# Mixtures of experts in one stage: gate and up products beside the router's chain, the experts' weights spread in four row tiles

## Chip, cores and metric

The kernel is one program on one core of a Trainium2 chip. The metric is the device time of one launch in microseconds, lower is better; the median of repeated runs is compared. All arithmetic spoken of here is float32.

## What is computed

The reference is a small transformer of four layers over `x` of shape (2, 512, 128), so 1024 tokens of width 128. Five of its blocks are mixtures of 8 experts with the best 2 taken per token. Four of them (`L1_cond`, `L2_cond`, `L2_cond2`, `L3_cond`) have this form, with `m = 64` hidden units per expert and a shared expert of 128:

```python
logits = (x @ wt.T + repeat(g @ wg.T, s)) / 2
scores = softmax(logits)                          # 8 experts
topk_w, topk_idx = top_k(scores, 2); topk_w /= topk_w.sum(-1) + 1e-20
gp = leaky(einsum('th,ehm->etm', x, w_gate))      # leaky(v) = v if v >= 0 else 0.01 v
up = einsum('th,ehm->etm', x, w_up)
y_all = einsum('etm,emh->eth', gp * up, w_down)
y = sum over the two chosen experts of topk_w * y_all
y = y + leaky(x @ sw_gate) * (x @ sw_up) @ sw_down
```

The fifth (`L0_ffn`) has 128 hidden units per expert, `silu` in place of `leaky`, no shared expert, and it moves the weight of an expert that is nobody's first choice to the most similar one that is (a similarity matrix of 8 by 8, threshold 0.7).

## The kernel before

The program is a row of stages. Each `Stage` opens a block in which every engine (TensorE `pe`, VectorE `dve`, ScalarE `act`, GpSimd `pool`, the DMA queue of SyncE `sp`) gets its own list of instructions, ordered by hand; waits on semaphores tie the lists together. A block ends when all five engines have come to its end. When a stage is left, GpSimd clears the stage's semaphores one by one; this falls at the head of GpSimd's list for the next stage. The activations stand in columns: 128 features on the partitions, 1024 tokens along the free dimension, in two halves of `N` = 512. `keep_busy` issues products on TensorE whose result nobody reads. A product of float32 stands in the trace as two records.

The stages that the change touches are named `l0f` (the fifth form) and `l1c`, `l2c`, `l2b`, `l3c` (the four alike). Each is made of two stages, one after the other:

- `route` (names `l1c_r_...`): 8 fillers on TensorE, then the logits of 8 token tiles (L1357, and L1359 for the `cond` term), then a chain of small VectorE instructions (softmax, two times `first_maximum`, the normalised weights, L1409 to L1434), each waiting for the one before it. Meanwhile TensorE runs 30 more fillers (L1374; none in `l0f`). Then 8 transposes (L1377) bring the weights to 8 partitions by 1024 tokens, and VectorE copies them to `cT` (L1463). In `l0f` the rerouting follows the chain and adds a product and a second copy. All weights of the experts are loaded by SyncE during this stage.
- `gated_experts` (names `l1c_x_...`): GpSimd makes `sel`, the 0/1 matrix of 8 rows that spreads a weight over an expert's hidden units (L1496, L1499), and TensorE waits for it. Then come the steps, one for each chunk of 128 hidden units and half of the tokens: 10 in the four stages alike (2 of the shared expert, 8 of the experts), 16 in `l0f`. In a step TensorE makes the gate product `psG` (L1518), the up product `psU` (L1521), the spread `psB` = `sel`.T @ `cT` with 8 rows (L1523), and the down product of the step before, accumulated in `psY` (L1509). ScalarE brings `psG` to SBUF (L1537), VectorE makes the leaky maximum (L1548), the product with `psU` (L1554) and the product with `psB` (L1558). At the end both halves of `psY` go to `Z` (L1539, L1563).

## Time and profile before

| | us |
|---|---|
| median of 3 runs | 2493.23 |
| range of the runs | 2487.9 to 2496.56 |
| time of the profiled execution | 2479.69 |
| span of the profiled execution | 2477.9 |
| TensorE busy over the span | 2091.5 (84%) |
| VectorE busy | 1292.7 (52%) |
| ScalarE busy | 947.5 (38%) |
| GpSimd busy | 230.3 (9%) |
| mean granted TensorE clock | 0.91 of full speed |

The profiled execution took 1.8 us more than its span. The profile's granted clock (`PEclk`) is 1.00 at 2.4 GHz and 0.50 at 1.2 GHz. Busy shares are averages over some forty stages that run one after the other.

### The profile page before, as it was taken

Reading aid. Unit: us, or ns where it says so; the run is one execution under the profiler, and the core shown is the slowest. Engines: PE = TensorE matmul, PEld = TensorE weight load, DVE = VectorE, ACT = ScalarE, POOL = GpSimd, SP = SyncE. Lnnn points to the kernel's source line nnn. Section 1 sums busy time; section 2 is a strip of 40 time slices with the busy share of each in tenths; the row PEclk is TensorE's granted clock in tenths of the full one; section 3 lists DMA queues with packets and bytes.
Section 4 is the critical chain, followed back from the end, with each engine's and each line's share of the span. In section 5 each row is a group of like instructions: output and inputs, shape, how many; then the busy total and the mean of one; then the engine's idle time right before and its main releaser. Section 6 shows DMA issues by size and latency. Waiting matters only on the chain. (4 is left out here: it accounts for less than half of the span.)

```text
span 2477.9 us, 35078 instructions
## 1 busy us (share of the span) xinstructions
PE 2091.5 (84%) x11511; PEld 1143.8 (46%) x11580; DVE 1292.7 (52%) x3511; ACT 947.5 (38%) x2408; POOL 230.3 (9%) x407
## 2 busy tenths in 40 slices
PE   3799799879969866997588798988888886899799
PEld 2455445535543333555335633444454553455543
DVE  4777457647733453674545543335344343777233
ACT  1566156446611121662113412313344342566133
POOL 0011000001100000110000000002242240001000
PEclk8999979989979897999799988989888998899899
DMA  2710200022100002220000002200000002400021
GB/s 55 183 40 1 69 6 1 11 73 71 38 27 0 17 4 63 65 65 7 22 2 1 4 16 69 68 17 6 15 0 15 10 5 65 117 1 1 15 73 59
DMA packets 85952, 85.32 MB, mean 34 GB/s; under 512 B 23494, under 2 KB 62826, under 8 KB 85802
## 3 DMA queue, kind: packets, MB, share of 16 engines
q1 hardware_dynamic: 85802, 83.45, 12.1%
q8 instruction: 79, 1.29, 0.2%
q14 instruction: 71, 0.58, 0.1%
HBM read 82.70 MB, written 16.42 MB: 40 GB/s over the span
## 5 line engine op out<-in xcount | busy, mean ns | idle before, releaser
L117 ACT ACT_TABLE_LOAD x40 | 51.3, 1283 | 260.9 <-PEq L90 260.9
L773 ACT ACTIVATE l1b_at_S<-l1b_at_S,l1b_at_nmax 128x513 f32<-128x513 f32 (+3 forms) x128 | 71.2, 557 | 57.1 <-DVE l1b_at_nmax L817 45.5
L773 ACT ACTIVATE l0b_at_S<-l0b_at_S,l0b_at_nmax 128x513 f32<-128x513 f32 (+3 forms) x128 | 71.2, 556 | 57.1 <-DVE l0b_at_nmax L817 45.5
L773 ACT ACTIVATE l0a_at_S<-l0a_at_S,l0a_at_nmax 128x512 f32<-128x512 f32 (+3 forms) x128 | 71.0, 555 | 48.3 <-DVE l0a_at_nmax L817 48.3
L817 DVE CUSTOM_DVE_ANT_0 l1b_at_S<-l1b_at_psS,l1b_at_bias,l1b_nnull 128x512 f32<-128x512 f32 (+3 forms) x128 | 65.2, 548 | 45.7 <-PE l1b_at_psS L707 37.0
L817 DVE CUSTOM_DVE_ANT_0 l0b_at_S<-l0b_at_psS,l0b_at_bias,l0b_nnull 128x512 f32<-128x512 f32 (+3 forms) x128 | 65.2, 548 | 45.6 <-PE l0b_at_psS L707 36.7
L773 ACT ACTIVATE l3b_at_S<-l3b_at_S,l3b_at_nmax 128x513 f32<-128x513 f32 (+3 forms) x128 | 71.2, 556 | 45.6 <-DVE l3b_at_nmax L817 45.5
L773 ACT ACTIVATE l0c_at_S<-l0c_at_S,l0c_at_nmax 128x513 f32<-128x513 f32 (+3 forms) x128 | 71.1, 556 | 44.0 <-DVE l0c_at_nmax L817 43.9
L2018 DVE TENSOR_TENSOR l2f_x_hid<-l2f_x_a,l2f_x_cb 128x512 f32<-128x512 f32 x64 | 44.3, 693 | 77.8 <-ACT l2f_x_a L1999 76.5
L817 DVE CUSTOM_DVE_ANT_0 l3b_at_S<-l3b_at_psS,l3b_T,l3b_nnull 128x512 f32<-128x512 f32 (+3 forms) x128 | 65.1, 547 | 36.7 <-PE l3b_at_psS L707 36.7
L2018 DVE TENSOR_TENSOR l3f_x_hid<-l3f_x_a,l3f_x_cb 128x512 f32<-128x512 f32 x64 | 44.3, 692 | 76.5 <-ACT l3f_x_a L1999 75.3
L817 DVE CUSTOM_DVE_ANT_0 l0c_at_S<-l0c_at_psS,l0c_T,l0c_nnull 128x512 f32<-128x512 f32 (+3 forms) x128 | 65.1, 548 | 34.4 <-PE l0c_at_psS L707 34.4
L817 DVE CUSTOM_DVE_ANT_0 l0a_at_S<-l0a_at_psS,l0a_T 128x512 f32<-128x512 f32 (+3 forms) x128 | 57.4, 487 | 45.0 <-PE l0a_at_psS L707 44.9
L1999 ACT ACTIVATE l2f_x_a<-l2f_x_psH,l2f_x_b 128x512 f32<-128x512 f32 x64 | 44.0, 687 | 77.0 <-PE l2f_x_psH L1971 77.0
L1999 ACT ACTIVATE l3f_x_a<-l3f_x_psH,l3f_x_b 128x512 f32<-128x512 f32 x64 | 44.0, 687 | 74.3 <-PE l3f_x_psH L1971 74.3
L2570 ACT ACTIVATE l3a_mix_Pm<-l3a_mix_ps,l3a_mix_nmax 128x256 f32<-128x256 f32 (+1 forms) x128 | 55.9, 444 | 42.9 <-DVE l3a_mix_nmax L2658 42.9
L1971 PE MATMUL l2f_x_psH<-Z,l2f_x_w 128*128 128x512 f32 x128 | 66.0, 608 | 4.4 <-DMA l2f_x_cb<-expert_weights 4.4
L1971 PE MATMUL l3f_x_psH<-cols,l3f_x_w 128*128 128x512 f32 x128 | 66.0, 609 | 3.3 <-DMA l3f_x_cb<-expert_weights 3.3
L2616 POOL TENSOR_TENSOR l3a_mix_Pm<-l3a_mix_Pm,l3a_mix_rinv 128x512 f32<-128x512 f32 (+1 forms) x64 | 59.0, 929 | 66.8 <-DVE l3a_mix_rinv L2665 66.4
L1961 PE MATMUL l3f_x_psY<-l3f_x_hid,l3f_x_w 128*128 128x512 f32 x128 | 64.6, 596 | 0.0
L1961 PE MATMUL l2f_x_psY<-l2f_x_hid,l2f_x_w 128*128 128x512 f32 x128 | 64.6, 596 | 0.0
L2658 DVE TENSOR_REDUCE l3a_mix_nmax<-l3a_mix_ps 128x2 f32<-128x512 f32 (+1 forms) x64 | 39.3, 614 | 48.1 <-PE l3a_mix_ps L2449 47.5
(1102 smaller groups left out, 4903.3 us busy)
## 6 DMA issues: line engine op xcount, KB each, us to landing
bias_copies_l0c<-bias_table_l0c SPq DMA_DIRECT2D x1, 5112.0 KB, 27.3
bias_copies_l0a<-bias_table_l0a SPq DMA_DIRECT2D x1, 5112.0 KB, 28.0
bias_copies_l3b<-bias_table_l3b SPq DMA_DIRECT2D x1, 5112.0 KB, 26.8
l0c_T<-bias_copies_l0c SPq DMA_DIRECT2D x4, 1024.0 KB, 8.9
l0a_T<-bias_copies_l0a SPq DMA_DIRECT2D x4, 1024.0 KB, 9.8
l0b_at_bias<-in_fside_16xSxS SPq DMA_DIRECT2D x16, 256.0 KB, 3.9
l1b_at_bias<-in_fside_16xSxS SPq DMA_DIRECT2D x16, 256.0 KB, 3.9
l2f_x_w<-in_L_ffn_W SPq DMA_DIRECT2D x16, 256.0 KB, 2.9
```

The costliest lines, as they stand in the source:

```text
L117: act.activation(st.sb(f"table_{func.name}{n}", [P, 1])[:, :], x, func, scale=0.0)
L773: act.activation(x, x, ACT.Exp, bias=nmax[:, s % 2, qt, h:h + 1], scale=-1.0, accum_out=rsum[:, s % 2, qt, h:h + 1]).then_inc(probs, 1)
L817: dve.tensor_tensor_reduce(out=S[:, s % 2, qt, h, 1:1 + n], in0=psS[:, i % 2 * 2 + h, 0:n], in1=add, scale=-1.0, scalar=nnull[:, b * TPB + ...
L1961: pe.matmul(psY[:, h, :], w2s[:, s, f, :], hid[:, j % 4, :], start=False, stop=False, skip_group_check=True).then_inc(y_out, 1)
L1971: pe.matmul(psH[:, j % 4, :], w1s[:, s, f * P:(f + 1) * P], x_cols[:, h * N:(h + 1) * N], start=True, stop=True).then_inc(h_out, 1)
L1999: act.activation(a[:, j % 4, :], psH[:, j % 4, :], func, bias=b1s[:, s, f:f + 1]).then_inc(a_out, 1)
L2018: dve.tensor_tensor(hid[:, j % 4, :], a[:, j % 4, :], cb[:, s, h * N:(h + 1) * N], ALU.mult)\
L2570: act.activation(Pm[:, i % 4, h, lo:2 * P], ps[:, pair * 2 + h, lo:2 * P], ACT.Exp, bias=nmax[:, i % 4, h:h + 1], accum_out=rsum[:, i % 4, ...
L2616: pool.tensor_tensor(x, x, rinv[:, i % 4, :].unsqueeze(2).to_broadcast([P, 2, 2 * P - lo]), ALU.mult)\
L2658: dve.tensor_reduce(nmax[:, i % 4, :], ps[:, pair * 2:pair * 2 + 2, first(t) * P:2 * P], AX.X, ALU.max, negate=True).then_inc(maxed, 1)
```

## The change

`route` and `gated_experts` of the five stages are replaced by one stage, `mixture`. In it:

- TensorE runs the 8 fillers and the logits as before and then goes on at once with the gate and up products of all steps (10 or 16), into three pairs of PSUM banks, two banks for each step; the fillers beside the chain are gone. Before step 8 (`TURN`) stand the transposes of the weights.
- ScalarE brings the up product to SBUF (`us`) as well. In the leaky form it writes 0.01 times the gate product into `hid`, and VectorE takes the maximum of that and the gate product in PSUM (`leak`); the first four of these stand between the router's instructions, the others behind them. GpSimd multiplies `hid` by `us`. All steps keep their own `hid`.
- The router's weights are written four times, at partitions 0, 32, 64 and 96 after the transposes (`r4`, `cT4`), and `sel` likewise. A `spread` is four products of 32 rows, each in its own row tile of the array and into its own bank, for four steps. VectorE multiplies `hid` by them, and the down products follow.
- In `l0f` the rerouting acts on `sel` and not on the weights; the counts are made on all partitions, ahead of step 6; 8 fillers are new there; the similarity matrix is loaded after the experts' gate and up weights.
- The weights of gate and up are loaded in halves. The stage has 29 semaphores; the two before had 13 and 8.

The diff, cut to its core:

```diff
@@ -1288,13 +1288,16 @@
             dve.tensor_copy(v_rows[:, :, :, 0:HD], y[:, :, :].rearrange("p t (h d) -> p t h d", d=HD))
-def first_maximum(link, dve, s, best, onehot, place, C):
+def first_maximum(link, dve, s, best, onehot, place, C, meanwhile=None):
     shape = [s.shape[0], s.shape[1], E]
     desc = C.desc[0:shape[0], None, :].to_broadcast(shape)
     link(dve.tensor_reduce(best, s, AX.X, ALU.max))
     link(dve.tensor_tensor(onehot, s, best.unsqueeze(2).to_broadcast(shape), ALU.is_equal))
-    link(dve.tensor_tensor(onehot, onehot, desc, ALU.mult))
+    link(dve.tensor_tensor(onehot, onehot, desc, ALU.mult), wait=False)
+    if meanwhile is not None:
+        meanwhile()
+    link.join()
     link(dve.tensor_reduce(place, onehot, AX.X, ALU.max))
     link(dve.tensor_tensor(onehot, desc, place.unsqueeze(2).to_broadcast(shape), ALU.is_equal))
...
+def mixture(nc, name, x_cols, router, wg, wu, wd, dst, C, norm, temper=1.0, group=None, shared=None, similarity=None):
+    leaky = shared is not None
+    chunk = DH if leaky else P
     per = P // chunk
-    steps = [(c, h) for c in range(n_chunks) for h in range(B)]
-    if sg is not None:
-        steps = [(-1, h) for h in range(B)] + steps
+    chunks = E * chunk // P
+    first = B if leaky else 0
+    steps = [(-1, h) for h in range(first)] + [(c, h) for c in range(chunks) for h in range(B)]
+    K = len(steps)
+    QUAD, ROWS = 4, 32
+    RING = (0, 1, 2, 3, 6, 7)
+    TURN = 8
...
+        def step_bank(k):
+            return RING[(k - first) % len(RING)]
+        @block.sync
+        def _(sp):
+            sp.dma_start(ws[:, :], router).then_inc(loaded, 16)
+            if group:
+                sp.dma_start(wc[:, :], group[0]).then_inc(loaded, 16)
+                sp.dma_start(gcol[:, :], group[1]).then_inc(loaded, 16)
+            if leaky:
+                for n in range(2):
+                    sp.dma_start(sw[:, n, :], shared[n]).then_inc(s_in, 16)
+            half = chunks * P // 2
+            sp.dma_start(gate[:, 0:half], wg[:, 0:half]).then_inc(w_in, 16)
+            sp.dma_start(up[:, 0:half], wu[:, 0:half]).then_inc(w_in, 16)
+            sp.dma_start(gate[:, half:2 * half], wg[:, half:2 * half]).then_inc(w_in2, 16)
+            sp.dma_start(up[:, half:2 * half], wu[:, half:2 * half]).then_inc(w_in2, 16)
+            if similarity is not None:
+                sp.wait_ge(sim_clear, 1)
+                for q in range(QUAD):
+                    sp.dma_start(sim[q * ROWS:q * ROWS + E, 0, :], similarity).then_inc(sims_in, 16)
+            if leaky:
+                sp.dma_start(sw[:, 2, :], shared[2]).then_inc(d_in, 16)
+            sp.dma_start(down[:, :, :], wd.rearrange("(c p) n -> p c n", p=P)).then_inc(d_in, 16)
+        @block.tensor
+        def _(pe):
+            def turn():
+                pe.wait_ge(w_ready, 1)
+                for t in range(NT):
+                    last = pe.transpose(ps[:, 6 + t // TPB, (t % TPB) * P:(t % TPB + 1) * P], r4[:, t, :, :],
+                                        C.ident[:, :])
+                    if t % TPB == TPB - 1:
+                        last.then_inc(turned, 1)
+            def spread(j):
+                for q in range(QUAD):
+                    k = first + QUAD * j + q
+                    c, h = steps[k]
+                    rows = slice(q * ROWS, (q + 1) * ROWS)
+                    last = pe.matmul(ps[:, step_bank(k), :], sel[rows, c, :], cT4[rows, h * N:(h + 1) * N],
+                                     start=True, stop=True, tile_position=(q * ROWS, 0))
+                last.then_inc(b_out, 1)
+            def out(k):
+                c, h = steps[k]
+                w = sw[:, 2, :] if c < 0 else down[:, c, :]
+                last = pe.matmul(ps[:, 4 + h, :], w, hid[:, k, :], start=k < B, stop=k >= K - B, skip_group_check=True)
+                if k >= K - B:
+                    last.then_inc(y_out, 1)
+            keep_busy(pe, ps[:, 0, :], C, 8)
+            pe.wait_ge(loaded, n_loads)
+            if group:
+                pe.wait_ge(gb_ready, 1)
+            for t in range(NT):
...
+            for k, (c, h) in enumerate(steps):
+                if similarity is not None and k == 6:
+                    pe.wait_ge(mask_ready, 1)
+                    for t in range(NT):
+                        last = pe.matmul(cnt[:, 0, :], C.ones[:, :], oh1[:, t, :], start=t == 0, stop=t == NT - 1)
+                    last.then_inc(counted, 1)
+                if k == TURN:
+                    turn()
+                if c < 0:
+                    pe.wait_ge(s_in, 32)
+                elif c < chunks // 2:
+                    pe.wait_ge(w_in, 32)
+                else:
+                    pe.wait_ge(w_in2, 32)
+                if k >= 3:
+                    pe.wait_ge(g_in, k - 2)
+                    pe.wait_ge(u_in, k - 2)
+                g, u = (sw[:, 0, :], sw[:, 1, :]) if c < 0 else (gate[:, c * P:(c + 1) * P], up[:, c * P:(c + 1) * P])
+                x = x_cols[:, h * N:(h + 1) * N]
+                pe.matmul(ps[:, 2 * (k % 3), :], g, x, start=True, stop=True).then_inc(g_out, 1)
+                pe.matmul(ps[:, 2 * (k % 3) + 1, :], u, x, start=True, stop=True).then_inc(u_out, 1)
+            pe.wait_ge(d_in, 32 if leaky else 16)
+            pe.wait_ge(g_in, K)
+            pe.wait_ge(u_in, K)
+            for k in range(first):
+                pe.wait_ge(p_in, k + 1)
+                out(k)
+            pe.wait_ge(sel_ready, 1)
+            pe.wait_ge(spread_in, 2)
+            spread(0)
+            for k in range(first, K):
+                done = k - first
+                pe.wait_ge(scaled, done + 1)
+                if done % QUAD == 1 and done + QUAD < K - first:
+                    spread(done // QUAD + 1)
+                out(k)
+        @block.scalar
+        def _(act):
+            load_table(act, st, ACT.Exp, x_cols[:, 0:1])
+            act.wait_ge(shifted, 1)
+            act.activation(s[:, :, :], s[:, :, :], ACT.Exp, scale=temper).then_inc(expd, 1)
+            if not leaky:
+                load_table(act, st, ACT.Silu, x_cols[:, 0:1])
+            for k in range(K):
+                act.wait_ge(g_out, k + 1)
+                if leaky:
+                    act.activation(hid[:, k, :], ps[:, 2 * (k % 3), :], ACT.Copy, scale=0.01).then_inc(small, 1)
+                else:
+                    act.activation(hid[:, k, :], ps[:, 2 * (k % 3), :], ACT.Silu).then_inc(g_in, 1)
+                act.wait_ge(u_out, k + 1)
+                if k >= 3:
+                    act.wait_ge(p_in, k - 2)
+                act.activation(us[:, k % 3, :], ps[:, 2 * (k % 3) + 1, :], ACT.Copy).then_inc(u_in, 1)
+                if k == TURN - 1:
+                    act.wait_ge(turned, 2)
+                    act.activation(cT4[:, N:2 * N], ps[:, 7, :], ACT.Copy).then_inc(spread_in, 1)
+            act.wait_ge(y_out, 2)
+            act.activation(dst[:, N:2 * N], ps[:, 5, :], ACT.Copy)
...
+            pool.memset(r4[:, :, :, :], 0.0).then_inc(r4_clear, 1)
+            for q in range(QUAD):
+                pool.wait_ge(made, q + 1)
+                pool.affine_select(out=v, in_=v, compare_op=ALU.not_equal, fill=1.0, base=-q * ROWS, pattern=pattern,
+                                   channel_multiplier=1).then_inc(made, 1)
...
+                pool.wait_ge(g_in, k + 1)
+                pool.wait_ge(u_in, k + 1)
+                pool.tensor_tensor(hid[:, k, :], hid[:, k, :], us[:, k % 3, :], ALU.mult).then_inc(p_in, 1)
...
+            def leak(*ks):
+                for k in ks if leaky else ():
+                    dve.wait_ge(small, k + 1)
+                    dve.tensor_tensor(hid[:, k, :], ps[:, 2 * (k % 3), :], hid[:, k, :], ALU.max).then_inc(g_in, 1)
...
+            link(dve.tensor_copy(s[:, :, :], L))
+            link(dve.tensor_reduce(m1[:, :], s[:, :, :], AX.X, ALU.max))
+            dve.tensor_tensor(s[:, :, :], s[:, :, :], over(m1), ALU.subtract).then_inc(shifted, 1)
+            dve.wait_ge(expd, 1)
+            link(dve.tensor_reduce(den[:, :], s[:, :, :], AX.X, ALU.add))
+            link(dve.reciprocal(den[:, :], den[:, :]))
+            link(dve.tensor_tensor(s[:, :, :], s[:, :, :], over(den), ALU.mult), wait=False)
+            leak(0)
+            link.join()
+            first_maximum(link, dve, s[:, :, :], m1[:, :], oh1[:, :, :], place[:, :], C, lambda: leak(1))
+            if similarity is not None:
+                dve.engine_nop().then_inc(mask_ready, 1)
+            link(dve.scalar_tensor_tensor(out=r[:, :, :], in0=oh1[:, :, :], scalar=-4.0, in1=s[:, :, :],
+                                          op0=ALU.mult, op1=ALU.add), wait=False)
+            leak(2)
+            link.join()
+            first_maximum(link, dve, r[:, :, :], m2[:, :], oh2[:, :, :], place[:, :], C)
+            link(dve.tensor_tensor(oh2[:, :, :], oh1[:, :, :], oh2[:, :, :], ALU.add), wait=False)
+            leak(3)
+            link.join()
+            link(dve.tensor_tensor(r[:, :, :], s[:, :, :], oh2[:, :, :], ALU.mult))
+            link(dve.tensor_tensor(den[:, :], m1[:, :], m2[:, :], ALU.add))
+            link(dve.tensor_scalar(den[:, :], den[:, :], norm[1], None, norm[0]))
+            link(dve.reciprocal(den[:, :], den[:, :]))
+            dve.wait_ge(r4_clear, 1)
+            if similarity is not None:
+                dve.wait_ge(counted, 1)
+                link(dve.tensor_copy(prim[:, :, :], cnt))
+            dve.tensor_tensor(r4[:, :, :, 0:E], r[:, :, :].unsqueeze(2).to_broadcast([P, NT, QUAD, E]),
+                              den[:, :].unsqueeze(2).unsqueeze(3).to_broadcast([P, NT, QUAD, E]), ALU.mult)\
+                .then_inc(w_ready, 1)
+            leak(*range(4, TURN))
...
+            dve.wait_ge(turned, 1)
+            dve.tensor_copy(cT4[:, 0:N], ps[:, 6, :]).then_inc(spread_in, 1)
+            leak(*range(TURN, K))
+            for k in range(first, K):
+                if (k - first) % QUAD == 0:
+                    dve.wait_ge(b_out, (k - first) // QUAD + 1)
+                dve.wait_ge(p_in, k + 1)
+                dve.tensor_tensor(hid[:, k, :], hid[:, k, :], ps[:, step_bank(k), :], ALU.mult).then_inc(scaled, 1)
+            dve.wait_ge(y_out, 1)
+            dve.tensor_copy(dst[:, 0:N], ps[:, 4, :])
```

`grouped_experts` and `rerouted_experts` now call `mixture`; `route` stays for two other stages.

## Rows read from the trace of the kernel before

**Rows 1.** Windows of the five stages, in microseconds: length, busy time, PEclk.
```profile
717.10:801.94 84.84, 69.52 (x172) 24.02 (x172) 32.39 (x72) 11.89 (x20) 2.12 (x2) 0.86 0.00 1
816.96:870.95 53.99, 48.73 (x113) 17.94 (x113) 26.19 (x53) 6.82 (x12) 1.17 (x2) 0.89 0.00 0
1241.79:1294.18 52.39, 47.30 (x114) 17.46 (x114) 26.20 (x53) 6.82 (x12) 1.17 (x2) 0.93 0.00 0
1435.48:1488.26 52.78, 47.53 (x113) 17.49 (x113) 26.18 (x53) 6.82 (x12) 1.17 (x2) 0.92 0.00 0
1636.74:1689.89 53.15, 47.59 (x113) 17.50 (x113) 26.18 (x53) 6.82 (x12) 1.17 (x2) 0.92 0.00 0
```

**Rows 2.** Timeline of `l1c`, the two ends of its window: start, length, instruction.
```profile
816.96 0.23 DVE L1409 COPY l1c_r_s<-l1c_r_L 128x64 f32<-128x64 f32 x1 [7.15 <-PE l1c_r_L L1359]
...
870.26 0.69 DVE L1563 COPY Z<-l1c_x_psY 128x512 f32<-128x512 f32 x1 [1.22 <-PE l1c_x_psY L1509]
```

**Rows 3.** Timeline of `l1c` between the router's logits and the first gate product.
```profile
816.86 4.45 PE L130 MATMUL l1c_r_spare<-filler,identb 128*128 128x512 bf16 x10
...
821.53 4.70 PE L130 MATMUL l1c_r_spare<-filler,identb 128*128 128x512 bf16 x19 [0.22 <-issue]
...
822.82 0.22 DVE L1434 TENSOR_TENSOR l1c_r_r<-l1c_r_r,l1c_r_den 128x64 f32<-128x64 f32 x1
...
826.06 1.04 PE L1377 MATMUL l1c_r_turned<-ident,l1c_r_r 128*8 128x128 f32 x8
...
827.14 1.21 DVE L1463 COPY l1c_cT<-l1c_r_turned 8x1024 f32<-8x1024 f32 x1 [4.09 <-PE l1c_r_turned L1377]
...
829.53 0.52 POOL L1496 MEMSET l1c_x_sel<- 8x512 f32 x1 [92.00 <-SPq L90]
...
830.90 2.08 PE L1518 MATMUL l1c_x_psG<-cols,l1c_sg 128*128 128x512 f32 x2 [3.80 <-POOL l1c_x_sel L1499]
```

**Rows 4.** Timeline of `l1c`, TensorE alone, one whole expert step.
```profile
845.49 1.02 PE L1518 MATMUL l1c_x_psG<-cols,l1c_wg 128*128 128x512 f32 x2
846.35 1.02 PE L1521 MATMUL l1c_x_psU<-cols,l1c_wu 128*128 128x512 f32 x2
847.30 1.12 PE L1523 MATMUL l1c_x_psB<-l1c_cT,l1c_x_sel 8*128 8x512 f32 x2
848.35 1.12 PE L1509 MATMUL l1c_x_psY<-l1c_x_hid,l1c_wd 128*128 128x512 f32 x2
849.31 0.59 PE L1518 MATMUL l1c_x_psG<-cols,l1c_wg 128*128 128x512 f32 x1
```

**Rows 5.** Timeline of `l1c`, ScalarE and VectorE in such a step.
```profile
846.55 0.60 ACT L1537 ACTIVATE l1c_x_gs<-l1c_x_psG 128x512 f32<-128x512 f32 x1 [3.23 <-PE l1c_x_psG L1518]
...
847.18 0.69 DVE L1548 SCALAR_TENSOR_TENSOR l1c_x_lk<-l1c_x_gs 128x512 f32<-128x512 f32 x1 [1.08 <-ACT l1c_x_gs L1537]
```

**Rows 6.** Timeline of TensorE in `l0c` and `l2a`, products in row tiles.
```profile
130.75 1.02 PE L707 MATMUL l0c_at_psS<-l0c_kT,l0c_qT 64*128 64x512 f32 x4
...
1344.17 1.12 PE L2192 MATMUL l2a_at_psS<-l2a_kT,l2a_qT 32*96 32x127 f32 x32
```

**Rows 7.** Instructions of L2616 and L2619 on GpSimd: nanoseconds minimum/median/maximum.
```profile
L2616 POOL TENSOR_TENSOR l3a_mix_Pm<-l3a_mix_Pm,l3a_mix_rinv x64: 612/1032/1041, 1714.9 to 2035.4; 128x512 f32<-128x512 f32 x48, 128x256 f32<-128x256 f32 x16
...
L2619 POOL TENSOR_TENSOR Y<-Y,l3a_bo x4: 2340/2342/2342, 1705.5 to 1991.4; 128x1024 f32<-128x1024 f32 x4
```

**Rows 8.** Timeline of `l3a`, a product of GpSimd and one of VectorE.
```profile
1722.61 1.04 POOL L2616 TENSOR_TENSOR l3a_mix_Pm<-l3a_mix_Pm,l3a_mix_rinv 128x512 f32<-128x512 f32 x1 [0.62 <-DVE l3a_mix_rinv L2665]
...
1723.03 1.17 DVE L2709 SCALAR_TENSOR_TENSOR l3a_mix_kg<-l3a_mix_gx,l3a_mix_low 128x512 f32<-128x512 f32 x1
```

**Rows 9.** Timeline of `l0f` up to its logits.
```profile
709.56 0.33 SPq L1338 DMA_DIRECT2D l0f_r_w<-in_L_ffn_gate_weight  x1
...
709.57 1.28 ACT L117 ACT_TABLE_LOAD   x1 [0.26 <-PEq L90]
...
713.40 3.58 PE L1357 MATMUL l0f_r_L<-l0f_r_w,cols 128*128 128x8 f32 x16 [4.72 <-DMA l0f_r_sim<-_L_ffn_similarity_matrix]
```

More of the change, by code:

```diff
@@ L1529, in _ @@
-        @block.scalar
-        def _(act):
-            if not leaky:
-                load_table(act, st, ACT.Silu, x_cols[:, 0:1])
-            for k in range(len(steps)):
-                act.wait_ge(g_out, k + 1)
-                if k >= 2:
-                    act.wait_ge(scaled, k - 1)
-                act.activation(gs[:, k % 2, :], psG[:, :], ACT.Copy if leaky else ACT.Silu).then_inc(g_in, 1)
-            act.wait_ge(y_out, len(steps))
-            act.activation(dst[:, N:2 * N], psY[:, 1, :], ACT.Copy)
+            if similarity is not None:
+                pool.memset(sim[:, :, :], 0.0).then_inc(sim_clear, 1)
+                pool.memset(same[:, :, :], 0.0).then_inc(made, 1)
+                v, pattern = same[:, 0, :], [[-1, E]]
+            else:
+                pool.memset(sel[:, :, :], 0.0).then_inc(made, 1)
+                v = sel[:, :, :].rearrange("p c (k m) -> p c k m", k=per)
+                pattern = [[-per, chunks], [-1, per], [0, chunk]]
@@ new lines, in _ @@
+            pool.memset(r4[:, :, :, :], 0.0).then_inc(r4_clear, 1)
[3 more added lines that the diff above has]
+                                   channel_multiplier=1).then_inc(made, 1)
+            if similarity is None:
+                pool.wait_ge(made, QUAD + 1)
+                pool.engine_nop().then_inc(sel_ready, 1)
+            for k in range(K):
+                pool.wait_ge(g_in, k + 1)
+                pool.wait_ge(u_in, k + 1)
+                pool.tensor_tensor(hid[:, k, :], hid[:, k, :], us[:, k % 3, :], ALU.mult).then_inc(p_in, 1)
@@ L1581, in rerouted_experts @@
-def rerouted_experts(nc, name, I, pre, x_cols, dst, C):
-    units = E * P
-    with ExitStack() as ctx:
-        cT, wg, wu, wd = (
-            ctx.enter_context(nc.sbuf_tensor(f"{name}_{n}", shape, F32))
-            for n, shape in (("cT", [E, TOK]), ("wg", [P, units]), ("wu", [P, units]), ("wd", [P, E, D])))
-        route(nc, name + "_r", x_cols, I[pre + "gate_weight"], C, cT, norm=(ALU.max, 1e-12),
-              similarity=I[pre + "similarity_matrix"],
-              ahead=((wg[:, :], I[pre + "gate"]), (wu[:, :], I[pre + "up"]),
-                     (wd[:, :, :], I[pre + "down"].rearrange("(c p) n -> p c n", p=P))))
-        gated_experts(nc, name + "_x", x_cols, wg, wu, wd, None, P, E, False, cT, C, dst)
+            def leak(*ks):
+                for k in ks if leaky else ():
+                    dve.wait_ge(small, k + 1)
+                    dve.tensor_tensor(hid[:, k, :], ps[:, 2 * (k % 3), :], hid[:, k, :], ALU.max).then_inc(g_in, 1)
@@ new lines, in over @@
+            def over(x):
+                return x[:, :].unsqueeze(2).to_broadcast([P, NT, E])
+            if group:
+                dve.wait_ge(loaded, n_loads)
+                for b in range(B):
+                    last = dve.tensor_copy(gb[:, b, :], gcol[:, b:b + 1].to_broadcast([DH, P]))
+                last.then_inc(gb_ready, 1)
+            dve.wait_ge(logits, 1)
+            link(dve.tensor_copy(s[:, :, :], L))
+            link(dve.tensor_reduce(m1[:, :], s[:, :, :], AX.X, ALU.max))
@@ new lines, in _ @@
+            leak(3)
[5 more added lines that the diff above has]
+            dve.wait_ge(r4_clear, 1)
+            if similarity is not None:
+                dve.wait_ge(counted, 1)
+                link(dve.tensor_copy(prim[:, :, :], cnt))
@@ new lines, in grouped_experts @@
+def grouped_experts(nc, name, I, pre, x_cols, dst, C):
+    mixture(nc, name, x_cols, I[pre + "wt"], I[pre + "w_gate"], I[pre + "w_up"], I[pre + "w_down"], dst, C,
+            (ALU.add, 1e-20), temper=0.5, group=(I[pre + "wg"], I["cond_64_T"]),
+            shared=(I[pre + "sw_gate"], I[pre + "sw_up"], I[pre + "sw_down"]))
+def rerouted_experts(nc, name, I, pre, x_cols, dst, C):
+    mixture(nc, name, x_cols, I[pre + "gate_weight"], I[pre + "gate"], I[pre + "up"], I[pre + "down"], dst, C,
+            (ALU.max, 1e-12), similarity=I[pre + "similarity_matrix"])
```

126 lines of the change are left out of this document (52 added, 74 removed).

## Prediction

> **What bounds the kernel now.** I read the busy shares first, then the windows of the five stages, then the timeline of one stage, and the rows of single instructions last. The busy shares say little: each stage has its own limit. The windows [rows 1] run in each stage from the copy of the logits to the end of the last copy into `Z`; [rows 2] shows these two ends in `l1c`. They are 84.84, 53.99, 52.39, 52.78 and 53.15 us long, 297.15 together, 12% of the span. Everything that the change shortens lies in them, but for the head of `l0f`.
>
> Two things fill such a window. First a stretch in which TensorE does no useful work: from 816.96, through the router's chain (its last instruction ends at 823.04, 6.1 us for 23 instructions), fillers until 826, transposes, a copy of 1.21 us on 8 partitions, the change of stages and GpSimd's making of `sel`, up to the first gate product at 830.90 [rows 3]: 13.9 us. In `l0f` the same stretch runs from 717.10 to 737.58. Then the steps. There TensorE is never idle for want of data: four products a step, started 0.86, 0.95, 1.05 and 0.96 us after one another, 3.82 us in all (845.49 to 849.31) [rows 4]. VectorE's three of 0.69 us and ScalarE's one of 0.60 [rows 5] are shorter than that. So TensorE's order sets the length of the steps, and VectorE's chain that of the first stretch.
>
> **What a product costs.** A float32 product of 512 columns takes 0.86 us where the next one has the same form, as from gate to up [rows 4]. The step is 3.82 and not 4 x 0.86 = 3.44; the 0.38 to 0.42 more lie around the product with 8 rows, which changes the form of the array and back. I charge 0.42 for each such excursion.
>
> **Row tiles.** Four records of 64 rows and 512 columns (two products) took 1.02 us, as long as the one product of [rows 4]; 32 records of 32 rows and 127 columns (16 products in four row tiles) took 1.12 [rows 6], where one after another they would need 16 x 127/512 x 0.86 = 3.4. So products in different row tiles run together, and a `spread` of four costs 0.86 + 0.42 = 1.28 us. If they did not, it would be 3.44 + 0.42.
>
> **The clock.** After the logits TensorE stands at 1.2 GHz: ten fillers from 816.86 take 4.45 us, and the 19 after 821.53 take 4.70, half the time for each [rows 3]. The first gate product, after a pause, takes 2.08 us at the low level, against 1.02 later [rows 3, 4]. With the gate and up products in place of the fillers I let them run 4.7 us at half speed, a loss of 2.35 us in each stage. The bounds are nothing (the clock is up already) and twice that.
>
> **One of the four stages alike, new, from the copy of the logits:**
> - gate and up of 10 steps, 20 x 0.86 = 17.2; low clock 2.35; the eight transposes with their excursion, 1.04 at full width [rows 3] + 0.23 = 1.27. Sum 20.8.
> - then all evictions are waited for: 0.25 + 0.60 [rows 5] = 0.85; two down products of the shared expert, 1.72; `spread(0)` 1.28; VectorE's first product with it, 0.69 + 0.15. Sum 4.7.
> - eight down products 6.88 and the second `spread` 1.28: 8.2. VectorE needs 8 x 0.73 for its products, less than TensorE, and stays ahead.
> - last product to the end of the copy: 0.17 + 0.69 + 0.1 = 0.96.
> Together 34.6 us.
>
> What must fit beside TensorE's 1.72 us a step: ScalarE has two copies, 1.20 [rows 5]; VectorE one maximum, 0.69; GpSimd one product of 128x512. GpSimd's take 1.03 (one operand broadcast) and, by half of the 128x1024 one, 1.17 [rows 7]; I take 1.17. All fit, with three pairs of banks between them. GpSimd's clearing of `r4` and the four passes over `sel` lie under the logits.
>
> The router's chain now has company in VectorE's list. It takes 6.1 us; four maxima add 2.8; the write of `r4` has 256 elements, 0.42 between 0.22 for 64 [rows 3] and 0.69 for 512 [rows 5], in place of 0.22. The maxima also wait. `leak(0)` waits for the first gate product at low clock plus 0.60, about 2.6 us after the logits; `leak(1)` for the second, 5.8. I get `w_ready` at 11.8 us. TensorE comes to the transposes, having done 8 steps, at 2.35 + 16 x 0.86 = 16.1. So the chain has some 4 us of slack, and step k's gate product, which needs `leak(k-3)`, finds it done. Behind the waiting `leak`s stands only the router; behind it only the transposes.
>
> The slack may be eaten by GpSimd. In `l3a` a VectorE instruction with two operands in SBUF, begun while a GpSimd product ran, took 1.17 us [rows 8]; L1548, also of 128x512 and with SBUF operands, took 0.69 with GpSimd idle [rows 5]. So it waited some 0.5 us. Three GpSimd products fall in the chain here; between nothing and 3 x 1.17 = 3.5 us more, still inside the slack, and at most 1 to 1.5 of it shows where steps 6 and 7 wait for `leak(3)` and `leak(4)`. I put 1.0 on each of the four stages: 35.6. The Trainium skill, SBUF — State Buffer, section "Who interferes with whom", says that a VectorE instruction with two SBUF inputs and a GpSimd one that reads SBUF exclude each other for the whole instruction; by that alone, with every small two-input instruction meeting a fresh GpSimd product, the loss would be the port rival below.
>
> The four windows sum to 212.3 before and 4 x 35.6 = 142.4 after: 69.9 saved.
>
> **`l0f`.** From the logits: 32 x 0.86 = 27.5; low clock 2.35; the counts with 128x128 weights, half of the logits' 3.58 at low clock [rows 9], 1.8; transposes 1.27; evictions 0.85; first `spread` and product 2.12; 16 down products 13.76 and three more `spread`s 3.84; end 0.96. Together 54.5 against 84.84: 30.4 saved. The rerouting on VectorE (14 small instructions and a copy to `sel`, below 6 us) follows the transposes' weights and ends some 8 us before `spread(0)`; the Silu table load, 1.28 [rows 9], falls under the first gate product. The head: the logits began at 713.40, waiting for the similarity matrix, with the router's weights asked for at 709.56 [rows 9]. Now they wait for those weights and for 8 fillers, at low clock 8 x 0.445 = 3.6 us from 709.7, so they begin no more than 0.2 earlier, but may run at full clock for a part: 0.2 to 2 us, I take 1.0.
>
> **At nothing.** The halved loads, issued in front of 7 us of logits. The longer clearing of semaphores: in `l1c` GpSimd's first instruction came 1.2 us after the copy's end at 828.35 with 13 to clear [rows 3]; 29 would take up to 2.6. Behind each of the five stages GpSimd's own first work is not waited for at once; if it were, 1.5 us each.
>
> **Sum.** 69.9 + 30.4 + 1.0 = 101 us. The profiled execution's own 2479.7 becomes 2378; the median 2493.2, which lies 0.5% above it, becomes 2392.
>
> **Rivals.**
> - Port: VectorE's small instructions each lose to a GpSimd product, the chain becomes the path in the four stages, 2 to 6 us each beyond my 1.0: 2400 to 2416. For it: [rows 8]. Against: three products only, and 4 us of slack. 0.10.
> - The row tiles don't run together: 12 `spread`s x 2.58 = 31 more, 2423. Against it [rows 6]. 0.03.
> - The clock is up from the logits on and the excursions are cheap: 5 x 2.35 + 4 less, 2376. The fillers of [rows 3] speak against. 0.08.
> - The products don't get in beside the chain (each waits for something in VectorE's order) and start behind `w_ready`: 4 x 8 and 12 us more, 2436. 0.02.
> - Slower: TensorE, whose products now come with waits on three engines, stays at 1.2 GHz through the new stages. They hold 4 x 27 + 47 = 155 us of its work beyond what I have at half speed, so 2493 - 101 + 155 = 2547; it decides from 65% of that work on. [Rows 4] show 1.02 a pair throughout the steps, though these had waits too. 0.01.
>
> **How the numbers follow.** The forecast, TensorE's list setting the pace, has 0.76: 2392. Its own range is 2380 to 2405. The range takes in the bounds of clock, excursions and port below and above, and 1.5 us for GpSimd behind each stage: 2370 to 2412. It leaves out the tiles, the late start, the low clock and a part of the port, 0.12. A change of 0.3% (7.5 us) is about what a measurement of this kernel can tell. Faster 0.98; within 0.3%, 0.01; slower 0.01.
>
> **What would show it.** The windows from the logits to `Z` near 36 us and 54 us; gate and up products 0.86 apart, with no gap before step 8; four `spread` products within 1.1 us; the transposes before `w_ready` never waited for; GpSimd's products near 1.17. I am wrong if TensorE waits for VectorE or GpSimd between steps 3 and 8, if a step takes over 1.8 us, or if PEclk in the windows is under 0.85.

## The result and the profile after

| | before | after |
|---|---|---|
| median, us | 2493.41 | 2383.44 |
| range of the runs | 2487.9 to 2496.56 | 2376.99 to 2386.17 |
| profiled execution: time / span | 2479.69 / 2477.9 | 2376.99 / 2375.2 |
| TensorE, VectorE, ScalarE, GpSimd busy | 2091.5, 1292.7, 947.5, 230.3 | 2014.5, 1263.8, 983.5, 311.9 |

The ratio of after to before is 0.9558, with a 95% interval of 0.9531 to 0.9584: 110 us faster in the medians, 102.7 between the two profiled executions. The forecast was 2392, in a range of 2370 to 2412.

The first view is that of the same five windows as [rows 1], from the copy of the logits to the end of the last copy into `Z`, in the kernel after. The columns are the window, its length, busy time of TensorE, its weight loads, VectorE, ScalarE and GpSimd, PEclk, and DMA.

```profile
716.97:768.39 51.42, 49.14 (x152) 21.51 (x151) 25.50 (x59) 21.50 (x37) 20.20 (x16) 1.00 0.03 10
785.47:820.45 34.98, 32.45 (x84) 13.26 (x84) 20.65 (x43) 13.39 (x23) 12.56 (x10) 0.93 0.00 0
1189.12:1223.67 34.55, 32.02 (x84) 13.12 (x84) 20.65 (x43) 13.39 (x23) 12.56 (x10) 0.94 0.00 0
1371.29:1405.20 33.91, 31.39 (x84) 12.97 (x84) 20.65 (x43) 13.39 (x23) 12.56 (x10) 0.96 0.00 0
1556.02:1591.01 34.99, 32.65 (x84) 13.50 (x84) 19.69 (x43) 13.39 (x23) 12.54 (x10) 0.91 0.00 0
```

They sum to 189.9 where [rows 1] sum to 297.15: 107.3 saved (33.4 in `l0f`, 73.9 in the four). TensorE is now busy for 49 of 51 us and 32 of 35. In the stretch from the stage's first load to the copy of the logits, `l0f` won 1.7 and the four others lost 7.1 together; the rest of the span is 0.8 shorter. 107.3 + 1.7 - 7.1 + 0.8 = 102.7.

Next, TensorE's timeline in `l1c` after, which answers to [rows 3] and [rows 4].

```profile
785.36 2.07 PE L1604 MATMUL l1c_ps<-cols,l1c_sw 128*128 128x512 f32 x2
787.23 1.91 PE L1605 MATMUL l1c_ps<-cols,l1c_sw 128*128 128x512 f32 x2
...
791.49 1.02 PE L1604 MATMUL l1c_ps<-cols,l1c_gate 128*128 128x512 f32 x2
...
799.21 1.02 PE L1605 MATMUL l1c_ps<-cols,l1c_up 128*128 128x512 f32 x2
800.41 1.10 PE L1604 MATMUL l1c_ps<-cols,l1c_gate 128*128 128x512 f32 x2 [0.18 <-issue]
...
802.21 1.04 PE L1555 MATMUL l1c_ps<-ident,l1c_r 128*128 128x128 f32 x8
...
805.66 1.02 PE L1605 MATMUL l1c_ps<-cols,l1c_up 128*128 128x512 f32 x2
807.57 1.95 PE L1572 MATMUL l1c_ps<-l1c_hid,l1c_sw 128*128 128x512 f32 x4 [0.89 <-ACT l1c_us L1638]
809.45 1.14 PE L1565 MATMUL l1c_ps<-l1c_cT,l1c_sel 32*128 32x512 f32 x8
811.40 1.12 PE L1572 MATMUL l1c_ps<-l1c_hid,l1c_down 128*128 128x512 f32 x2 [0.81 <-DVE l1c_hid L1745]
812.46 1.14 PE L1565 MATMUL l1c_ps<-l1c_cT,l1c_sel 32*128 32x512 f32 x8
813.53 6.28 PE L1572 MATMUL l1c_ps<-l1c_hid,l1c_down 128*128 128x512 f32 x14
```

The first gate product starts 0.1 us *before* the logits are copied; in [rows 3] it started 13.9 us after. The first four products take 6.13 us, at first at 1.2 GHz; from 791.49 on each takes 0.86 (start to start). Three places remain where TensorE waits: 0.34 us more than the 0.86 before the gate product of step 7 (799.21 to 800.41), 1.05 between the last up product (805.66 + 0.86) and the shared expert's down products, and 0.81 between the first spread and the experts' first down product, which waits for VectorE (811.40). The second spread, four products of 32 rows, moves what follows it by 1.07 (812.46 to 813.53). The last lines of the window are the copies into `Z`, 819.85 plus 0.60.

In VectorE's timeline of the same stage, some small instructions of the router take five times as long as their likes; below them stand GpSimd's two products of that time, and then its ten products of the stage in one row (nanoseconds minimum, median, maximum).

```profile
792.31 0.22 DVE L1302 TENSOR_TENSOR l1c_oh<-desc,l1c_place 128x64 f32<-128x64 f32 x1
792.57 1.21 DVE L1699 SCALAR_TENSOR_TENSOR l1c_r<-l1c_oh,l1c_s 128x64 f32<-128x64 f32 x1
...
794.54 1.27 DVE L1296 TENSOR_TENSOR l1c_oh<-l1c_r,l1c_m 128x64 f32<-128x64 f32 x1
...
797.60 1.21 DVE L1708 TENSOR_TENSOR l1c_den<-l1c_m 128x8 f32<-128x8 f32 x1
...
799.28 0.43 DVE L1715 TENSOR_TENSOR l1c_r<-l1c_r,l1c_den 128x256 f32<-128x256 f32 x1
799.63 1.88 DVE L1676 TENSOR_TENSOR l1c_hid<-l1c_ps,l1c_hid 128x512 f32<-128x512 f32 x3
```

```profile
792.43 1.27 POOL L1666 TENSOR_TENSOR l1c_hid<-l1c_hid,l1c_us 128x512 f32<-128x512 f32 x1 [1.24 <-ACT l1c_us L1638]
794.46 1.26 POOL L1666 TENSOR_TENSOR l1c_hid<-l1c_hid,l1c_us 128x512 f32<-128x512 f32 x1 [0.76 <-DVE l1c_hid L1676]
```

```profile
L1666 POOL TENSOR_TENSOR l1c_hid<-l1c_hid,l1c_us x10: 1262/1266/1274, 789.9 to 807.5; 128x512 f32<-128x512 f32 x10
```

VectorE's instructions at 792.57 and 794.54 end 0.1 us behind GpSimd's, which end at 793.70 and 795.72: each waited for the rest of the running product. Both read two tensors from SBUF. The maxima (L1676), one operand of which is in PSUM, take 0.69 beside GpSimd as well. The chain's last instruction (L1715) ends 14.2 us after the logits in place of the 11.8 predicted, and behind it stand the three maxima of steps 4 to 6, the first of which step 7 waits for: hence the 0.34.

### The profile page after: what moved, and what is told of

It is laid out like the page before. It is cut to its first block and busy times, and to the rows that moved or that the text cites. A ratio compares the mean times of both kernels' runs of the same rounds, so it can differ in the third digit from the quotient of the medians.

```text
span 2375.2 us, 34963 instructions
## 1 busy us (share of the span) xinstructions
PE 2014.5 (85%) x11383; PEld 1128.8 (48%) x11448; DVE 1263.8 (53%) x3458; ACT 983.5 (41%) x2469; POOL 311.9 (13%) x484
## 5 line engine op out<-in xcount | busy, mean ns | idle before, releaser
L817 DVE CUSTOM_DVE_ANT_0 l0a_at_S<-l0a_at_psS,l0a_T 128x512 f32<-128x512 f32 (+3 forms) x128 | 57.4, 486 | 41.4 <-PE l0a_at_psS L707 41.2
```

The costliest lines, as they stand in the source:

```text
L817: dve.tensor_tensor_reduce(out=S[:, s % 2, qt, h, 1:1 + n], in0=psS[:, i % 2 * 2 + h, 0:n], in1=add, scale=-1.0, scalar=nnull[:, b * TPB + ...
```

## The experiments

All were run beside the kernel before on the same chip, and are read by the same five windows. On the first chip (the rows from "after, repeated" to "GpSimd behind the chain") the kernel before had a median of 2486.6 us, on the second 2487.75. "Heads" are the five stretches from a stage's first load to its copy of the logits, added.

| kernel | median, us | ratio, 95% | `l0f` | four alike | sum | heads |
|---|---|---|---|---|---|---|
| before (first profile) | | | 84.84 | 53.99 to 52.39 | 297.15 | 48.9 |
| after (first profile) | 2383.44 | 0.9558, 0.9531 to 0.9584 | 51.42 | 33.91 to 34.99 | 189.9 | 54.3 |
| after, repeated | 2384.23 | 0.9587, 0.9564 to 0.9609 | 51.42 | 33.82 to 35.13 | 188.9 | 48.8 |
| spread in one row tile | 2451.41 | 0.9844, 0.9817 to 0.9871 | 69.51 | 44.96 to 46.59 | 253.1 | 46.2 |
| products behind the chain | 2411.19 | 0.9692, 0.967 to 0.9715 | 62.29 | 38.35 to 38.36 | 215.7 | 49.6 |
| GpSimd behind the chain | 2382.5 | 0.9573, 0.9552 to 0.9594 | 51.43 | 33.99 to 34.65 | 189.1 | 50.3 |
| spread with 128 rows | 2412.38 | 0.9682, 0.9653 to 0.971 | 60.43 | 38.33 to 39.55 | 216.9 | 53.6 |
| spread ahead of shared | 2380.28 | 0.957, 0.9548 to 0.9592 | 51.42 | 32.70 to 33.91 | 184.1 | 48.5 |
| fillers between the logits | 2390.54 | 0.9612, 0.9588 to 0.9636 | 51.42 | 34.03 to 34.79 | 189.3 | 56.1 |
| these two together | 2389.11 | 0.9594, 0.9571 to 0.9617 | 55.96 | 33.01 to 33.59 | 189.5 | 57.8 |

### The kernel after, unchanged

> The changed kernel again, as the standard for the runs beside it: 2383, windows of 51.4, 35.0, 34.6, 33.9 and 35.0 us from the copy of the logits to the last copy into Z. If the longer heads of the four stages (logits at 1.2 GHz, 7 us in all) belong to the change, they come back; if they are the clock's own moods, they differ by some us.

It shows what a profile varies by: `l0f` is the same to 0.01 us, the four differ by up to 0.8, and the heads, 54.3 in the first profile, are 48.8 here. The heads of the four stages alone were 41.4 before the change, 48.5 in the first profile after it and 43.3 in this one; in the kernel with one row tile, whose heads have the same code, they are 40.4. So the 7.1 us that the four heads seemed to lose vary from profile to profile and are not shown to be the change's. The rest of the span varies more: it was 2131.9 before, 2131.0 in the first profile after, and is 2143.8 here. The sum of 102.7 above thus describes those two executions and no others; the windows are what can be compared.

### One row tile for all four products of a spread

```diff
-                    rows = slice(q * ROWS, (q + 1) * ROWS)
+                    rows = slice(0, ROWS)
                     last = pe.matmul(ps[:, step_bank(k), :], sel[rows, c, :], cT4[rows, h * N:(h + 1) * N],
-                                     start=True, stop=True, tile_position=(q * ROWS, 0))
+                                     start=True, stop=True, tile_position=(0, 0))
```

> All four products of a spread are sent to the first row tile. Theory (tiles run together, four cost the time of one): each of the 12 spreads takes 3 x 0.86 = 2.6 us more, together 31 us, 2414. Rival (the spreads hide behind VectorE's products, or the tiles never ran together): no more than 5 us, 2388.

Measured: 67 us slower than the unchanged kernel on the same chip, windows +64.2, twice the 31 of the theory. TensorE's timeline in `l1c`, and the windows of the first spread and of all behind it:

```profile
829.83 3.69 PE L1565 MATMUL l1c_ps<-l1c_cT,l1c_sel 32*128 32x512 f32 x8
834.30 1.13 PE L1572 MATMUL l1c_ps<-l1c_hid,l1c_down 128*128 128x512 f32 x2 [0.78 <-DVE l1c_hid L1745]
835.36 7.02 PE L1565 MATMUL l1c_ps<-l1c_cT,l1c_sel 32*128 32x512 f32 x8
842.31 8.00 PE L1572 MATMUL l1c_ps<-l1c_hid,l1c_down 128*128 128x512 f32 x14
```

```profile
829.83:835.36 5.53, 4.75 (x11) 1.70 (x11) 1.80 (x3) 0.00 (x0) 0.00 (x0) 1.00 0.00 0
835.36:850.95 15.59, 14.95 (x23) 5.54 (x22) 3.85 (x7) 0.60 (x1) 0.00 (x0) 0.67 0.00 0
```

The first spread, at full clock, takes 3.69 in place of 1.14: 2.55 more, the 2.58 of the theory. Times 12 that is 31. The second takes 7.02: TensorE has gone to 1.2 GHz, and stays there for part of the down products (8.00 in place of 6.28). That is 5.9 + 1.7 in `l1c` on top of the first 2.5. The four tiles run together, then, which refutes the rival; but the kernel with one tile says more than that, since the clock fell in it too. `l2c`, `l2b` and `l3c` look like `l1c`. In `l0f` it was another way round:

```profile
752.00 5.53 PE L1565 MATMUL l0f_ps<-l0f_cT,l0f_sel 32*128 32x512 f32 x8 [0.84 <-issue]
...
772.68 3.69 PE L1565 MATMUL l0f_ps<-l0f_cT,l0f_sel 32*128 32x512 f32 x8
...
779.93 3.70 PE L1565 MATMUL l0f_ps<-l0f_cT,l0f_sel 32*128 32x512 f32 x8
```

The clock falls within the first spread, the second takes 7.19, but the third and the fourth run at full clock, and so do the down products behind them (3.70 and 6.28). So the fall is frequent here and not certain. What makes it fall, the longer spread or the 32 rows in it, needed another kernel.

### The same products with all 128 rows

`sel` and the weights hold four equal copies, so a product over all 128 rows gives four times the weight; the normalisation is divided by four.

```diff
-                    last = pe.matmul(ps[:, step_bank(k), :], sel[rows, c, :], cT4[rows, h * N:(h + 1) * N],
-                                     start=True, stop=True, tile_position=(q * ROWS, 0))
+                    last = pe.matmul(ps[:, step_bank(k), :], sel[:, c, :], cT4[:, h * N:(h + 1) * N],
+                                     start=True, stop=True)
...
-            link(dve.tensor_scalar(den[:, :], den[:, :], norm[1], None, norm[0]))
+            link(dve.tensor_scalar(den[:, :], den[:, :], norm[1], 4.0, norm[0], ALU.mult))
```

> Each product of a spread takes all 128 rows (the four copies of a weight add up, and the weights are divided by 4), so there are no row tiles, but the whole array works. In the run with one tile the spreads of 32 rows were not only 2.6 us longer each; the granted clock fell to half in the second one. Theory (an array of which a quarter works lets the clock fall): here it stays up, the 12 spreads cost 2.6 us more each and give back some 0.4 where the form changes, together 26 to 31 us, 2412. Rival (the clock fell for another reason, such as four products in a row with one wait): 60 us or more again, 2447.

TensorE's timeline in `l1c`, and the windows of `l0f` and `l1c`:

```profile
818.10 3.60 PE L1564 MATMUL l1c_ps<-l1c_cT,l1c_sel 128*128 128x512 f32 x8
822.47 1.12 PE L1571 MATMUL l1c_ps<-l1c_hid,l1c_down 128*128 128x512 f32 x2 [0.78 <-DVE l1c_hid L1744]
823.44 3.60 PE L1564 MATMUL l1c_ps<-l1c_cT,l1c_sel 128*128 128x512 f32 x8
826.87 6.17 PE L1571 MATMUL l1c_ps<-l1c_hid,l1c_down 128*128 128x512 f32 x14
```

```profile
716.24:776.67 60.43, 58.17 (x152) 26.49 (x151) 25.51 (x59) 21.51 (x37) 20.26 (x16) 1.00 0.03 9
794.42:833.68 39.26, 36.95 (x84) 15.99 (x84) 19.70 (x43) 13.40 (x23) 12.66 (x10) 0.93 0.00 0
```

The same number of products, one after another, and PEclk stays at 1.00 in `l0f` and 0.93 in `l1c`, as after; none of the twelve spreads of this kernel takes more than 3.67. The windows are 28.0 longer than in the repeated run. So the four tiles are worth 28 us, 2.3 a spread, beside a kernel that has no change of form, and the 33 us that the one-tile kernel lost beyond the 31 of the theory came where each product filled only 32 of the array's rows. The length of the spreads is thus excluded as the cause. The two kernels still differ in two things at once, the rows filled and the row tile itself; which of them lets the clock fall is not shown. The two timelines also price the change of form: without it, two of the steps between (822.47 to 823.44, 823.44 to 826.87) take 0.97 and 3.43, and the last seven down products 6.17; with it 1.06, 1.07 for what would be 0.86, and 6.28. That is 0.09 + 0.21 + 0.11 = 0.41 for an excursion; I had charged 0.42.

### All products behind the router's chain

```diff
+            if similarity is not None:
...
+            keep_busy(pe, ps[:, 0, :], C, 17 if group else 8)
+            pe.wait_ge(w_ready, 1)
             for k, (c, h) in enumerate(steps):
-                if similarity is not None and k == 6:
...
-            leak(0)
...
-            leak(*range(4, TURN))
+            leak(*range(0, TURN))
```

The counts of `l0f` are made ahead of the fillers, and `leak(1)` to `leak(3)` go with the others. Nothing else changes: no second stage, the same spreads.

> The gate and up products wait for the router's weights, with 17 fillers (8 in l0f) beside the chain, and all leaky maxima stand behind it. Theory (the merging itself, with its cheaper hand-over, and the fewer spreads brought most of the gain; the overlap hides only a chain of 6.4 us and pays 2.7 of it back in low clock): four stages 3.5 us longer each, l0f 5, together 19 us, 2402. Rival (the overlap is the main part, worth the whole stretch of 14 to 20 us a stage): 60 us or more, 2443.

Its TensorE timeline in `l0f`, and then in `l1c`:

```profile
718.73 3.58 PE L1588 MATMUL l0f_ps<-l0f_oh,ones 128*128 128x8 f32 x16 [3.21 <-DVEq L1699]
722.16 3.57 PE L130 MATMUL l0f_ps<-filler,identb 128*128 128x512 bf16 x8
725.53 1.92 PE L1606 MATMUL l0f_ps<-cols,l0f_gate 128*128 128x512 f32 x2
...
793.17 5.12 PE L130 MATMUL l1c_ps<-filler,identb 128*128 128x512 bf16 x17
799.56 1.13 PE L1606 MATMUL l1c_ps<-cols,l1c_sw 128*128 128x512 f32 x2 [1.27 <-DVE l1c_r L1714]
```

The windows grow by 26.8: 4.0 a stage in the four, as expected to half a microsecond, and 10.9 in `l0f` instead of 5, because there the counts and the fillers now run at 1.2 GHz (3.58 and 3.57, the counts took 1.85 in the kernel after) and the first gate product begins 10.0 us after the logits. The overlap, which the change is named after, is worth 27 of the 107 us. In `l1c` this kernel splits the gain: 53.99 before, 38.36 here, 34.98 after. Of the first 15.6 us, 7.7 come from the stretch up to the first gate product (13.9 became 6.3, since the change of stage, the making of `sel` and the transposes no longer stand in it) and 8.0 from the steps. In all five stages the stretch to the first gate product is 40 us shorter here than before (54.7 became 25.2 in the four together, 20.5 became 10.0 in `l0f`), without any overlap.

### GpSimd's products behind the chain

`us` gets a buffer for each step, so that nobody waits for GpSimd, and GpSimd waits for the router's weights.

```diff
-        us = st.sb("us", [P, 3, N])
+        us = st.sb("us", [P, K, N])
...
-                if k >= 3:
-                    act.wait_ge(p_in, k - 2)
...
+            pool.wait_ge(w_ready, 1)
             for k in range(K):
                 pool.wait_ge(g_in, k + 1)
```

> GpSimd's products wait for the router's weights too, with a buffer of the up product for every step, so nothing of GpSimd runs beside the chain. Theory (the lock on the shared port makes small instructions of VectorE last 1.2 us, hidden by the slack of TensorE's list): those of 1.2 us fall back to 0.22, the chain ends 3 us earlier, the four windows change by less than 0.5 us each, the time by less than 3 us. Rival (the chain sets the time): 4 x 3 us faster, 2371. Second rival (GpSimd becomes late at the end): 1 to 2 us a stage slower, 2391.

The three instructions of `l1c` that took 1.21, 1.27 and 1.21 us, in this kernel's VectorE timeline:

```profile
796.98 0.23 DVE L1698 SCALAR_TENSOR_TENSOR l1c_r<-l1c_oh,l1c_s 128x64 f32<-128x64 f32 x1
...
798.44 0.23 DVE L1296 TENSOR_TENSOR l1c_oh<-l1c_r,l1c_m 128x64 f32<-128x64 f32 x1
...
800.46 0.17 DVE L1707 TENSOR_TENSOR l1c_den<-l1c_m 128x8 f32<-128x8 f32 x1
```

The chain ends at 11.7, 11.8, 11.1 and 11.5 us after the logits (14.2, 13.8, 13.1, 14.1 in the kernel after), and TensorE no longer stops before step 7. Yet the time is the same within the intervals, and the windows sum to 189.1. So VectorE does wait for GpSimd, 2.0 to 2.6 us a stage, and all but the 0.34 us lies in the slack of the chain. The 0.34 stood in three of the four stages of the profile after (not in `l3c`), together 1.0 us, which is less than these runs can tell.

### The first spread ahead of the shared expert's down products

```diff
-            for k in range(first):
-                pe.wait_ge(p_in, k + 1)
-                out(k)
             pe.wait_ge(sel_ready, 1)
             pe.wait_ge(spread_in, 2)
             spread(0)
+            for k in range(first):
+                pe.wait_ge(p_in, k + 1)
+                out(k)
```

> In the four stages alike the first spread goes ahead of the shared expert's two down products, so that these lie beside VectorE's first product with the spread. Theory (at that place TensorE's list sets the time and stands idle for 0.8 us): 0.8 to 1.0 us a stage, 4 us in all, too little for the timed runs to show for sure, 2380; the windows show it, l0f stays at 51.4. Rival (VectorE comes late elsewhere): no change of the windows.

```profile
803.13 1.02 PE L1605 MATMUL l1c_ps<-cols,l1c_up 128*128 128x512 f32 x2
804.99 1.14 PE L1565 MATMUL l1c_ps<-l1c_cT,l1c_sel 32*128 32x512 f32 x8 [0.84 <-DVE l1c_hid L1676]
806.06 1.98 PE L1572 MATMUL l1c_ps<-l1c_hid,l1c_sw 128*128 128x512 f32 x4
807.88 1.02 PE L1572 MATMUL l1c_ps<-l1c_hid,l1c_down 128*128 128x512 f32 x2
```

From the last up product to the experts' first down product it is 4.75 us, where the kernel after needs 5.74 (805.66 to 811.40): VectorE's first product now runs beside the shared expert's two. The windows are 1.2 shorter in the mean of the four (0.4 to 2.4, as the low clock at their start differs) and unchanged in `l0f`, which has no such products; 1.0 of the 1.2 is this. The profile shows the 4 us; the medians (2380.28, and 2384.23 for the unchanged kernel on another chip) don't resolve them.

### Fillers between the logits

The idea was to hold the clock up, so that the first gate products run at 2.4 GHz.

```diff
                     last = pe.matmul(L[:, t, :], gb[:, t // TPB, :], wc[:, :], start=False, stop=True)
+                if group and t < NT - 1:
+                    keep_busy(pe, ps[:, 0, :], C, 1)
```

> In the four stages one filler follows the logits of each token tile but the last. Theory (the logits, products of 8 columns, let the clock fall, and the first three gate and up steps pay for it): the clock stays up, logits 8.4 us instead of 7 to 8.4 with 1.5 us of fillers in them, windows 2.5 us shorter each; together 8 to 12 us, 2373. Rival (the clock falls all the same): 7 fillers at half speed, 3 us longer a stage, 12 us slower, 2396.

The windows of the logits of `l1c` in the unchanged kernel, in halves, and those of `l2c` with the fillers:

```profile
777.40:780.60 3.20, 3.10 (x20) 2.94 (x20) 0.00 (x0) 0.00 (x0) 0.67 (x1) 1.00 0.71 210
780.60:783.80 3.20, 3.20 (x14) 3.03 (x14) 0.00 (x0) 0.00 (x0) 0.00 (x0) 0.51 0.23 67
```

```profile
1187.00:1189.20 2.20, 2.09 (x14) 1.97 (x14) 0.00 (x0) 0.00 (x0) 0.67 (x1) 1.00 0.83 253
1189.20:1195.60 6.40, 6.40 (x27) 5.70 (x27) 0.00 (x0) 0.00 (x0) 0.00 (x0) 0.51 0.16 46
```

The theory falls. The clock drops midway through the logits with fillers between them as without, and the fillers only lengthen the heads: 50.5 us for the four, where the kernels with the same heads but without these fillers have 40.4 to 48.5. The windows are the same. The median is 6 us above that of the repeated run, half of the 12 that the rival gave. Why the clock drops there stays open; no kernel here held it up.

The last kernel joins this edit and the one before it.

> The two edits together: they lie in different stretches, so the sum of both, 12 to 16 us, 2370; if the clock falls all the same, 2392.

Its four windows are short like the spread-first ones (33.0 to 33.6), its heads long like the fillers'; the expected gain of 12 to 16 us did not come, and the median of 2389 is near the 2392 given for a clock that falls all the same. Its `l0f`, whose code both edits leave as it was, took 55.96 instead of 51.42, and its TensorE timeline there shows the low clock that I had predicted and the kernel after did not have:

```profile
714.32 3.42 PE L1581 MATMUL l0f_ps<-l0f_ws,cols 128*128 128x8 f32 x16
717.60 2.05 PE L1606 MATMUL l0f_ps<-cols,l0f_gate 128*128 128x512 f32 x2
...
724.06 1.02 PE L1606 MATMUL l0f_ps<-cols,l0f_gate 128*128 128x512 f32 x2
```

## Why the prediction held, and what it mis-sized

The order of the argument held: TensorE's list sets the pace, the chain of the router is all but hidden, the tiles run together. The sizes erred nearly all the same way. The windows and the head of `l0f` were to give 101 us and gave 107.3 + 1.7 = 109.0, 8 more, and the median came out at 2383 where 2392 was forecast. That the 101 stands so near the 102.7 between the profiled executions is luck: the heads of the other four stages were 7.1 longer in that one profile, a term that the sum does not have and that the repeated run mostly does not show.

One sign that the prediction had set against itself did appear: TensorE waits for VectorE between steps 3 and 8, 0.34 us before step 7 in three stages. The sum had charged 1.0 us for just this wait, so the sign was drawn sharper than the sum. The slack was also smaller than the "some 4 us" of the prediction: in `l1c` the transposes begin 2.5 us behind the chain's end (799.71 to 802.21), and the gate product of step 7, which needs the first maximum behind the chain, had none left.

**The four stages alike.** Predicted 35.6 each, measured 34.6 in the mean (138.4 for 142.4).
- Gate and up with 0.86 each, 17.2: held. Low clock 2.35: measured 2.7, 2.3, 1.6 and 3.1 (in `l1c` 6.13 for four products of 3.44), mean 2.4. It varies by stage and run, within the bounds.
- Transposes 1.27: 0.87 (802.21 to 803.08). They have all 128 rows and 128 columns like the products around them, and no excursion shows. That was my error of reading: in [rows 4] the 0.23 belongs to products of few rows.
- Port loss 1.0: 0.34 in three stages and nothing in one. The mechanism is there, and larger than I thought per instruction (1.21 for 0.22), but the slack took it. The chain without it was forecast at 11.8 us, and without GpSimd in the way it ends at 11.1 to 11.8; with it at 13.1 to 14.2, inside the 3.5 that I had set as its bound. The Trainium skill, SBUF — State Buffer, section "Who interferes with whom", has the rule of whole-instruction exclusion; this trace agrees, with the 1.21 against 0.22 above, and with the maxima from PSUM left alone at 0.69. The rule told what would happen, and only the slack told what it would cost.
- Evictions, shared expert, first spread and product, 4.7: 4.88 (806.52 to 811.40), of which the wait for the last evictions 1.05 for 0.85. Eight down products and the second spread, 8.2: 8.15. The end 0.96: 0.90.
- GpSimd's product 1.17: 1.27. TensorE waited for it nowhere in `l1c`.

**`l0f`.** Predicted 54.5, measured 51.42. The low clock's 2.35 were absent (PEclk 1.00 over the window), the transposes again 0.4 less, the counts 1.70 for 1.8 (727.17 to 728.87 in the timeline), the first spread and product 1.94 for 2.12. The same stage with the low clock took 55.96 in another kernel: both lie within the bounds I had set, and neither was to be foreseen from the trace of before.

**Head of `l0f`.** Predicted 1.0 less, measured 1.7: the logits take 2.35 us in place of 3.58 [rows 9], 1.2 of it, and don't wait for the similarity matrix.

**At nothing.** The longer clearing of semaphores is there: GpSimd's first instruction behind `l1c` comes at 822.75, 2.3 us after the last copy's end at 820.45; at the same place it was 0.8 before (870.95 to 871.78), where `gated_experts` left 8 semaphores to clear. The difference is the 1.5 that the prediction names. (`route` has 12 semaphores in the kernel before, not 13; the sum does not feel it.) TensorE's first product there waits for a DMA until 823.02. Behind `l2c` a little does show: TensorE's first product of the next stage's own work comes 4.4 us after the window's end in place of 3.8, and of the two small copies of VectorE ahead of it, which take 0.50 and 0.45 there beside GpSimd's late instructions and took 0.20 and 0.22 before, it waits for the second. That is 0.6 us at one place, where the prediction has nothing. The span outside heads and windows cannot settle it: 0.8 shorter in the first profile, 12 longer in the repeated one.

**The rivals.** Port: the mechanism real, the cost hidden. Row tiles: refuted. The kernel that sends the products to one tile lost not 31 but 67 us, since I had priced the products alone and not what goes with them in the clock. No overlap: 27 us in the windows instead of the 44 I gave. Clock up: true of `l0f` only. Slower at 1.2 GHz: did not occur in the kernel after, PEclk 0.91 to 1.00 in the windows; but the one-tile kernel shows PEclk of 0.80 to 0.88 there, so a new order of products can hold the clock down.

## What to carry to other kernels

Read a stage's length off the one engine whose list has no gaps, and price each reordering by the slack between chains: a lock on VectorE that makes an instruction five times as long cost a third of a microsecond here. When a chain of small instructions keeps a large engine waiting, more may come from the hand-overs around it (a change of stage, tables made late, copies on 8 partitions) than from the overlap itself: of the 107 us here, 40 came with the shorter way to the first gate product, 27 with the overlap and 28 with the row tiles, and no run separates the other 12. Products of 32 rows did best packed in four tiles; left in one they cost their own time, and as much again in the clock.
